# Moving the product that picks the gate rows into the third gate/up piece

**Profiler page.** How to read it: one execution, slowest core, us unless ns; L and a number is a source line. 1 busy time by engine, 2 the same in 40 slices (tenths; PEclk the granted TensorE clock), 3 DMA queues, 4 the chain that set the end, 5 groups by cost and what they waited for, 6 DMA issues and landing times. The chain is left out here.

```text
span 1912.2 us, 37200 instructions
## 1 busy us (share of the span) xinstructions
PE 1796.5 (94%) x11577; PEld 1047.7 (55%) x11577; DVE 1556.7 (81%) x3213; ACT 1419.8 (74%) x2958; POOL 1184.6 (62%) x1189
## 2 busy tenths in 40 slices
PE   4557999999999999999999999999999999999997
PEld 2434555555555555555555555555555555555553
DVE  8887888888787788888877888788887878789993
ACT  8665777777777777777777777777787777776753
POOL 7765666566665666666666666656666665656652
PEclk9668999999999999999999999999999999999998
DMA  6334445344444444444444444434444443444322
GB/s 211 100 88 100 104 113 126 99 115 119 115 109 107 121 104 117 117 120 104 110 115 115 113 113 115 113 104 116 124 104 109 120 123 101 114 103 105 90 69 59
DMA packets 342116, 211.47 MB, mean 111 GB/s; under 512 B 275200, under 2 KB 281856, under 8 KB 341920
## 3 DMA queue, kind: packets, MB, share of 16 engines
q1 hardware_dynamic: 341920, 209.10, 43.0%
HBM read 125.93 MB, written 17.30 MB: 75 GB/s over the span
## 5 line engine op out<-in xcount | busy, mean ns | idle before, releaser
L480 PE MATMUL bank<-wgTh,xqT 128*128 128x512 f16 (+1 forms) x1536 | 556.8, 363 | 15.3 <-DMA xqT<-xqs 15.2
L480 PE MATMUL bank<-wuTh,xqT 128*128 128x512 f16 (+1 forms) x1536 | 556.3, 362 | 0.0
L1068 POOL TENSOR_TENSOR stage<-stage,hs 128x512 f32<-128x512 f32 (+1 forms) x192 | 190.4, 992 | 435.6 <-DVE stage L1276 435.6
L604 PE MATMUL bank<-wdTh,work 128*128 128x512 f16 x704 | 269.4, 383 | 12.7 <-DMA work<-stage 12.7
L480 PE MATMUL bank<-wgTl,xqT 128*128 128x512 f16 (+1 forms) x768 | 278.3, 362 | 0.0
L480 PE MATMUL bank<-wuTl,xqT 128*128 128x512 f16 (+1 forms) x768 | 278.2, 362 | 0.0
L605 PE MATMUL bank<-wdTl,work 128*128 128x512 f16 x704 | 267.9, 381 | 0.0
L606 PE MATMUL bank<-wdTh,work 128*128 128x512 f16 x704 | 267.8, 380 | 0.0
L480 PEld LDWEIGHTS bank<-wgTh,xqT 128*128 128x128 f16 x1536 | 157.1, 102 | 163.2 <-DMA xqT<-xqs 28.9
L1121 POOL TENSOR_TENSOR stage<-stage,hinv 128x512 f32<-128x512 f32 (+1 forms) x192 | 240.0, 1252 | 8.2 <-DVE hinv L1361 8.1
L480 PEld LDWEIGHTS bank<-wuTh,xqT 128*128 128x128 f16 x1536 | 163.8, 107 | 129.1 <-issue 1.3
(11 more groups left out here) (208 smaller groups left out, 3914.5 us busy)
## 6 DMA issues: line engine op xcount, KB each, us to landing
mb<-max_dram SPq DMA_DIRECT2D x64, 512.0 KB, 4.0
x<-in_x_dram SPq DMA_DIRECT2D x64, 256.0 KB, 2.8
cf<-in_ctx_dram SPq DMA_DIRECT2D x64, 256.0 KB, 3.1
cn<-in_ctx_dram SPq DMA_DIRECT2D x64, 256.0 KB, 3.3
wb<-warp_dram SPq DMA_DIRECT2D x128, 128.0 KB, 3.0
out_dram<-ob SPq DMA_DIRECT2D x64, 256.0 KB, 3.0
xb<-in_x_dram SPq DMA_DIRECT2D x60, 256.0 KB, 2.6
work<-stage SPq DMA_TRANSPOSE x192, 3.1
```

Source lines behind the costliest of these rows:

```text
L480: i = e.matmul(o[:, 0:width], x, w[:, c, n0:n0 + width], start=first and k < 2, stop=last and k >= 4)
L604: e.matmul(DOWN[:, :], hi, wdT[0][:, c0 + c, :], start=(c0 + c == 0), stop=False)
L1068: e.tensor_tensor(blocks(hx[:, n0:n0 + w]), blocks(hx[:, n0:n0 + w]), per_block(hs2[:, n0 // BLOCK:(n0 + w) // BLOCK]), ALU.mult).then_inc ...
```

**Timings so far.**

| what | before |
|---|---|
| time, median of 3 runs | 1913.4 us (1912.2 to 1914.21) |
| profiled execution: time, span | 1913.92 us, 1912.2 us |
| TensorE (PE) busy | 1796.5 us, 94% |
| VectorE (DVE) busy | 1556.7 us, 81% |
| ScalarE (ACT) busy | 1419.8 us, 74% |
| GpSimd (POOL) busy | 1184.6 us, 62% |
| mean granted TensorE clock | 0.974 of full speed |
| transpose `xqT`<-`xqs` (L344), issue to landing | 3.1 / 3.5 / 5.1 us (min / median / max) |
| waits of TensorE's weight loads at L480 for that transpose | 28.9 us in 36 times |
| a turn with a gate product and no pick: last gate product to the third piece | 1643.66 to 1644.21, 0.55 us |
| a turn with a pick: the transpose issued, the product that reads it | 1269.37, 1273.23 |

**Task.**

```python
gate_in = jnp.concatenate([q, k, v], axis=-1)
ig = jnp.transpose(gate_in @ igate_w.T + igate_b, (0, 2, 1))
fg = jnp.transpose(gate_in @ fgate_w.T + fgate_b, (0, 2, 1))
...
log_f_cum = jnp.cumsum(jax.nn.log_sigmoid(fg), axis=-1)
log_fg_mat = log_f_cum[:, :, :, None] - log_f_cum[:, :, None, :]
log_D = jnp.where(ltr, log_fg_mat + ig[:, :, None, :], -jnp.inf)
max_log_D = jnp.max(log_D, axis=-1, keepdims=True)
D = jnp.exp(log_D - max_log_D)
...
gate = fp4_linear(x, w_gate)      # 512 -> 1408
y = fp4_linear(x, w_up)           # 512 -> 1408
h = jax.nn.silu(gate) * y
return fp4_linear(h, w_down)      # 1408 -> 512
```

**Change tried.** The pick product of a tile (four matmuls, L548) is no longer issued ahead of the third gate/up piece. It is issued inside that piece, behind the fifth of its 24 matmuls, through the tile seven ahead of the piece's own. The first two pick products, which the opening stage issues by itself (tiles 3 and 7), stay where they were, so 14 of the 16 move. The waits of the pick product, its operands and its bank are the same.

```diff
@@ pe_gu @@
             rider = t.back(-2)
+
+            gates = t.back(-7)
             for c in range(EC):
                 hi, lo = xqT[t.parity][:, c, :], xqT[t.parity][:, EC + c, :]
                 first, last = c == 0, c == EC - 1
                 for k, (o, x, w) in enumerate(((g, hi, wgT[0]), (y, hi, wuT[0]), (g, hi, wgT[1]), (y, hi, wuT[1]), (g, lo, wgT[0]), (y, lo, wuT[0]))):
+                    if n == 2 and (c, k) == (0, 5) and t.has(2) and gates.live(NT):
+                        pe_pick_mm(e, gates)
                     if n == 2 and c >= 2 and t.has(2) and rider.live(NT):
                         pe_u_part(e, rider, 6 * (c - 2) + k)
@@ pe_turn @@
             if t1.live(NT):
                 pe_gate_mm(e, t1)
-                pe_pick_mm(e, t1)
             if t8.live(NT):
                 pe_gu(e, t8, 2)
```

**Effect.** New time over old: 0.998, so close to no change.

| what | before | after |
|---|---|---|
| time, median of 20 runs each | 1914.66 us | 1910.54 us |
| ratio after / before | | 0.998, interval 0.9973 to 0.9987 |
| span of the profiled execution | 1912.2 us | 1911.3 us |
| PE busy | 1796.5 us | 1801.1 us |
| DVE / ACT / POOL busy | 1556.7 / 1419.8 / 1184.6 us | 1557.1 / 1419.9 / 1182.7 us |

What follows compares the result with a forecast made beforehand. TensorE, 94% busy, was taken to bound a turn, almost as tightly VectorE through the quantized rows' transpose. 1 us from turns with a pick plus 1 to 1.5 us through next turns gave 1913.4 - 2.4 = 1911.0 us, range 1904.5 to 1915.5.

Steps and rivals of the forecast that it cites:

- What the removed wait is worth to TensorE: Turns with a pick: no work added, the wait for the gate copy removed, so TensorE saves 0.66 us per fourth turn.
- That the transpose limits these turns: Steady stage: VectorE's last piece of quantized rows, transposed by DMA before the next gate/up product, binds almost as tightly as TensorE.
- The 0.36 us: Before the product reading the transpose: start 3.86 us after issue, median landing 3.5 us, so about 0.36 us to win.
- That the transpose is issued 0.16 us later: Pick starts 0.16 us later; VectorE, without idle time from forget-gate scan to quantized-row write, passes this on to the transpose.
- How much reaches the end: Most of TensorE's 9.2 us in 14 turns does not reach the end; 2.4 us of kernel time does.
- The first term: Turns with a pick, quick transpose landing: 0.05 to 0.1 us gained for each fourth turn, 1 us in all.
- the second term: Following turns: down product ends earlier, VectorE starts earlier, some transpose waits shorten; another 1 to 1.5 us.
- The sum of 2.4 us: Whole kernel: 1 us from turns with a pick plus 1 to 1.5 us through next turns, 1913.4 to 1911.0 us.
- The saving of 0.66 us: TensorE per fourth turn: 2.16 - 0.55 - 0.95 = 0.66 us around the pick, 9.2 us in 14 turns.

**Why the prediction was right in its time and wrong in its steps.**

The prediction said 1911.0 us against 1913.4 us, a gain of 2.4 us, most likely within 0.2%; measured were 1910.54 us against 1914.66 us, a ratio of 0.998 (0.9973 to 0.9987), about 4 us faster. The time lies in the range and the sign is right; the gain is well over the 2.4 us, and it lies at the edge of the 0.2% within which it was thought most likely, with the interval on both sides. The main cause of the gain is that TensorE no longer stands idle for ScalarE's copy of the gate product: 0.59 us in each of the turns with a pick, 7.7 us in 13 turns, are gone from its waits, and an undisturbed turn with a pick takes 28.85 us instead of 29.24. With the pick left in front and only the gate product made 0.65 us earlier, so that the copy is covered, the same turn takes 28.60 us and the kernel's ratio to the kernel before is 0.9957.

**What the removed wait is worth to TensorE.** The prediction held that the change adds no work, counted no new wait, and had TensorE save 0.66 us per turn with a pick. That step failed: 0.39 us remain. Five gate/up products moved from between the pick and the first attention product to ahead of the pick. The attention product overwrites the bank that ScalarE still reads four times for the pick result; with 12 products between them the reads were done, with 7 they are not, and that place costs 0.72 us (0.42 + 0.30) instead of 0.38 (0.16 + 0.22). The sum by rows is: pick later by 0.16 us, its own stretch shorter by 0.08 (0.87 against 0.95), attention product 0.34 dearer, five products (0.82) fewer behind it: 0.16 - 0.08 + 0.34 - 0.82 = -0.40 us. With the pick behind the tenth product the interval in front of the attention product grew from 0.42 to 1.23 us and the kernel was slower than before, ratio 1.0038.

**That the transpose limits these turns.** The prediction named the transpose of the quantized rows as the second limit, close behind TensorE, with about 0.36 us to win in front of it. The limit held. With the attention products moved two places later the new wait vanished, but the interval at the end of a turn grew from 0.22 to 0.42 us in front of the transpose and the ratio stayed at 0.9981. The 0.36 us rest on a median landing of 3.5 us, and the turn that the prediction read had less: its weight load had itself waited for the transpose until 3.75 us after the issue at 1269.37, so 0.11 us were left there. The timeline of PE, before:

```profile
1273.12 0.10 PEld L480 LDWEIGHTS bank<-wgTh,xqT 128*128 128x128 f16 x1 [0.23 <-DMA xqT<-xqs]
1273.23 0.38 PE L480 MATMUL bank<-wgTh,xqT 128*128 128x512 f16 x1
```

With the change this load starts 3.59 us after the issue; why the landing itself came sooner was not tried. TensorE's wait for the transpose in the steady stage rose from 11.5 to 15.0 us with the change, and to 20.4 us in that run.

**That the transpose is issued 0.16 us later.** This step failed, and in the change's favour. The scan of the forget gates did start later, counted from the gate product, but by 0.08 us only, since the pick's own stretch got shorter; and the write of the quantized rows came 0.14 us sooner (12.40 us after the last gate product instead of 12.54). A VectorE operation on 8 columns took 0.16 us instead of 0.42: TensorE's attention products end sooner, so GpSimd's multiply of their result is over before VectorE comes to that operation. With the gate product earlier and the pick in front, the operation takes 0.43 us again, and the stretch from scan to write 8.54 us again. The Trainium skill, page "SBUF — State Buffer", section "Who interferes with whom", says that a VectorE instruction with two inputs in SBUF contends with a GpSimd instruction that reads SBUF, and that the pair of ports which the two share is an exclusive lock. The traces agree: the operation has two such inputs, and before the change it ended at 1598.48 when the multiply ended at 1598.46.

**How much reaches the end.** The prediction counted 0.05 to 0.1 us for each turn with a pick, taking away 0.16 us for the transpose, and another 1 to 1.5 us by way of the next turns. The first term, 1 us in all, was too small: ten of 14 turns gained 0.20 to 0.40 us, 3.4 us together. In the other four the transpose lands late, and they came out 0.0 to 0.3 us longer, 0.8 us together, so 2.6 us are left. For the second term no sign was found: most turns behind a pick are as long as before (26.41 to 26.43 us), and in the two profiles the 39 turns without a pick were together 1.7 us longer, not shorter. The sum of 2.4 us came out close by luck: the first term was 1.6 us too small, and the second, 1 to 1.5 us, did not show. The saving of 0.66 us, taken too large, did not enter the sum, since the transpose was taken as the tighter limit.

**What stays open.** Why the product behind the transpose starts over 4.2 us after its issue in 14 of the turns up to the 54th tile, in the same 14 turns before and after the change, was not tried. Three of the four turns above are among them. Nor was it tried why the transposes of all four came later still with the change (4.43 to 4.88 us in the first of them, from issue to the product that reads it). This took some 0.8 us from this change's effect. The other turns and the opening stage also differ by 1.7 and 0.75 us between the two profiles, so how much of the timed 4 us comes from the turns with a pick is not settled beyond the 2.6 us counted there.

**What to carry to other kernels.**

A wait can be covered by moving the producer earlier or the consumer later. Moving the consumer later also moves everything that must be read out of its bank before the next writer: count the products on both sides, not only those ahead of it. Here the earlier producer gave 0.64 us per turn and the later consumer 0.39. Before adding up a saving on the busiest engine, look for the second limit of the same turn; where a weight load waits for a DMA and its product does not, the time from the load's start to the product's start tells how little slack is left (0.11 us in one turn before the change, 0.02 us after).

**What the runs showed of the hardware that was not expected.**

- A VectorE operation of 128x8 elements with two SBUF inputs takes 0.16 us alone, and beside a GpSimd multiply of 128x512 it lasts until 0.02 to 0.03 us after the end of the multiply: in the kernel before 0.42 us in turns with a pick, 0.72 us in most others. It counts as busy time in the profile, not as idle.
- From the end of ScalarE's last read of a bank to the start of TensorE's next weight load or product that was held back by it took 0.18 and 0.20 us. Behind such a wait the next product comes 0.30 us after the attention product, against 0.22 without a wait. The weight load starts only 0.03 us ahead of the attention product there (1590.58 and 1590.61), against 0.16 without a wait; that this causes the 0.08 us was not tried.
- Transposes of one size take 3.0 to 5.2 us from issue to landing in one execution, and mostly the same turns are late in every kernel of this study.
